# A vision tower with experts: prologue reordered, class folding moved into the first group, expert outputs regrouped through DRAM

## The edit

Prologue: the small vectors, the local key and value weights and their gain row are now issued on the sync queue behind the first group's images instead of on ScalarE's queue, and the second group's first block goes ahead of the class weights. TensorE runs the first two convolution blocks before the local folding; VectorE splits block 1 and block 2 before it folds; the class folding and the class norm are done inside the first group's body.

End: slots are 256 instead of 266 columns, without gaps. The down product has slots on partitions (two halves of 128) and channels along the free axis. Each expert's output is copied by ScalarE, stored to a DRAM tensor, and loaded back as 14 partitions x 18 tiles x 256 into one of two row tensors (`o_first` overlies the first experts' slots, so its loads wait until ten experts have been read; `o_second` lies elsewhere). The last tile's slots come by eight loads of their own. VectorE makes the combine weights during the experts; they are all transposed after the last expert, and then 19 tiles are multiplied, added and stored, with four buffers instead of two.

```diff
-SLOTS = NT * TS
+SLOTS = IMGS * CAP
+LASTS = SLOTS - (NT - 1) * TS
+O_FREE = -(-NT * C // (2 * SLOTS))
...
+        expert_rows = nc.dram_tensor("expert_rows", [E, SLOTS, C], F32, kind="Internal").ap()
...
+        with ExitStack() as stack:
+            o_first = sb("o_first", [P, NT, C])
+        stack = ctx
+        xb = sb("xb", [P, E, 2, SLOTS])
+        with ExitStack() as stack:
+            o_second = sb("o_second", [P, NT, C])
+        stack = ctx
+        o_turned = (o_first, o_second)
...
+            sp.dma_start(col_vectors[:, :, :], a["cols"]).then_inc(fold_in, 16)
+            weight(wkv, "la_wkv", fold_in)
+            row("la_ln_kv_g", fold_in)
+            load(1, 0)
             weight(gwkv, "ga_wkv", class_in)
             row("ga_ln_kv_g", class_in)
             weight(router, "w_router", class_in)
-            load(1, 0)
...
+            def experts_out(e):
+                sp.wait_ge(down_moved, e + 1)
+                sp.dma_start(expert_rows[e, :, :].rearrange("(q p) c -> p q c", p=P), o_sb[:, e % 2, :, :])\
+                    .then_inc(o_out[e % 2], 16)
+            def experts_back(e):
+                sp.wait_ge(o_out[e % 2], 16 * (e // 2 + 1))
+                p = TS * (e % 8)
+                sp.dma_start(o_turned[e // 8][p:p + TS, 0:NT - 1, :],
+                             expert_rows[e, 0:SLOTS - LASTS, :].rearrange("(t s) c -> s t c", s=TS)).then_inc(o_in, 16)
+            def last_back(half):
+                sp.wait_ge(o_cleared, 2)
+                for i in range(LASTS):
+                    sp.dma_start(o_turned[half][i:EH:TS, NT - 1, :], expert_rows[8 * half:8 * half + 8, SLOTS - LASTS + i, :])\
+                        .then_inc(o_last_in, 16)
+            for e in range(E):
+                experts_out(e)
+                if e > 8:
+                    experts_back(e - 1)
+                if O_FREE <= e < O_FREE + 4:
+                    sp.wait_ge(up_done, O_FREE)
+                    experts_back(2 * (e - O_FREE))
+                    experts_back(2 * (e - O_FREE) + 1)
+            experts_back(E - 1)
+            last_back(0)
+            last_back(1)
             for t in range(NT):
                 sp.wait_ge(y_made, t + 1)
                 n = R if t < NT - 1 else LASTR
-                sp.dma_start(out[t * R:t * R + n, :], y_rows[0:n, t % 2, :]).then_inc(out_sem[t % 2], 16)
-            sp.wait_ge(out_sem[0], 16 * ((NT + 1) // 2))
-            sp.wait_ge(out_sem[1], 16 * (NT // 2))
+                sp.dma_start(out[t * R:t * R + n, :], y_rows[0:n, t % 4, :]).then_inc(out_sem[t % 4], 16)
+            for i in range(4):
+                sp.wait_ge(out_sem[i], 16 * len(range(i, NT, 4)))
...
+            pool.wait_ge(disp_done, NT)
+            pool.memset(o_second[:, NT - 1, :], 0.0).then_inc(o_cleared, 1)
+            pool.wait_ge(up_done, O_FREE)
+            pool.memset(o_first[:, NT - 1, :], 0.0).then_inc(o_cleared, 1)
...
+                if not tail:
+                    shift_keys(1, gwk_fold)
...
             split_hi(0, 0)
-            act.wait_ge(fold_in, 48)
-            scale_values(wkv, wv_fold, "la_ln_kv_g")
             split_hi(0, 1)
             conv_move(0, 0, 0)
             conv_move(0, 0, 1)
+            split_hi(0, 2)
+            act.wait_ge(fold_in, 48)
+            scale_values(wkv, wv_fold, "la_ln_kv_g")
             shift_keys(0, wk_fold)
-            split_hi(0, 2)
-            act.wait_ge(class_in, 48)
-            scale_values(gwkv, gwv_fold, "ga_ln_kv_g")
             conv_move(0, 0, 2)
             conv_move(0, 0, 3)
             split_hi(1, 0)
             conv_move(0, 0, 4)
             conv_move(0, 0, 5)
-            shift_keys(1, gwk_fold)
+            act.wait_ge(class_in, 48)
+            scale_values(gwkv, gwv_fold, "ga_ln_kv_g")
             split_hi(1, 1)
...
                 act.wait_ge(down_done, e + 1)
-                for m in range(2):
-                    act.activation(xb[:, m, :, e, :],
-                                   ps[:, 4 + 2 * (e % 2) + m, 0:SLOTS].rearrange("p (t s) -> p t s", t=NT), ACT.Copy)\
-                        .then_inc(down_moved, 1)
-            for t in range(NT):
-                act.wait_ge(outs_turned, t + 1)
-                if t >= 2:
-                    act.wait_ge(y_done, t - 1)
-                act.activation(o_rows[0:EH, t % 2, :, :], ps[0:EH, t % 2, :], ACT.Copy).then_inc(outs_moved, 1)
+                if e >= 2:
+                    act.wait_ge(o_out[e % 2], 16 * (e // 2))
+                act.activation(o_sb[:, e % 2, :, :], ps[:, 4 + e % 2, :].rearrange("p (q c) -> p q c", q=2), ACT.Copy)\
+                    .then_inc(down_moved, 1)
+            for t in range(1, NT, 2):
+                act.wait_ge(comb_turned, t + 1)
+                act.activation(comb_t[0:EH, t, :, :], ps[0:EH, t % 4, 0:C].rearrange("p (k r) -> p k r", k=2)[:, :, 0:R],
+                               ACT.Copy).then_inc(comb_moved[1], 1)
...
+                if first:
+                    pe.wait_ge(pre_v, SQ_DONE)
+                    for m in range(2):
+                        last = pe.matmul(ps[:, 7, 1:2], mean_ones[:, :], small[:, 4 + m:5 + m], start=(m == 0), stop=(m == 1))
+                    last.then_inc(pre, 1)
...
             conv_first()
+            conv_part(0, 2 * NPR, 2 * NPR)
             pe.wait_ge(masks_made, MASKS)
             pe.wait_ge(fold_in, 48)
-            turn_keys(0, wkv)
-            value_bias(0, wkv, "la_ln_kv_b")
-            for m in range(2):
-                last = pe.matmul(ps[:, 5, 0:1], mean_ones[:, :], cols["class_emb"][:, m:m + 1],
-                                 start=(m == 0), stop=(m == 1))
-            last.then_inc(pre, 1)
-            conv_part(0, 2 * NPR, 6)
+            turn_keys(5, wkv)
+            value_bias(ps[:, 4, 0:2], wkv, "la_ln_kv_b")
+            pe.wait_ge(values_scaled, 2)
+            value_means(2, wv_fold)
+            conv_part(0, 4 * NPR, 2 * NPR)
             pe.wait_ge(class_in, 48)
-            turn_keys(1, gwkv)
-            value_bias(1, gwkv, "ga_ln_kv_b")
...
-            pe.wait_ge(values_scaled, 2)
-            value_means(0, wv_fold)
-            conv_part(0, 2 * NPR + 6, 6)
-            pe.wait_ge(values_scaled, 4)
-            value_means(1, gwv_fold)
-            conv_part(0, 2 * NPR + 12, 3 * NPR - 18)
-            pe.wait_ge(pre_v, SQ_DONE)
-            for m in range(2):
-                last = pe.matmul(ps[:, 7, 1:2], mean_ones[:, :], small[:, 4 + m:5 + m], start=(m == 0), stop=(m == 1))
-            last.then_inc(pre, 1)
-            conv_part(0, 5 * NPR - 6, NPR + 6)
...
             turn_window_sums(0, 0)
             conv_part(1, 0, 24)
             turn_red_hat(0)
+            value_bias(ps[:, 6, C:C + 2], gwkv, "ga_ln_kv_b")
+            for m in range(2):
+                pe.matmul(ps[:, 6, C + 2:C + 3], mean_ones[:, :], cols["class_emb"][:, m:m + 1], start=(m == 0), stop=(m == 1))
+            for m in range(2):
+                pe.matmul(ps[:, 6, C + E:C + 2 * E], mean_ones[:, :], router[:, m, :], start=(m == 0), stop=(m == 1))
+            pe.wait_ge(values_scaled, 4)
+            value_means(6, gwv_fold)
...
-                    pe.wait_ge(down_moved, 2 * e - 2)
-                for m in range(2):
-                    last = pe.matmul(ps[:, 4 + 2 * (e % 2) + m, 0:SLOTS], w_proj[:, e, P * m:P * m + P],
-                                     hid[:, e % 2, 1, :], start=True, stop=True)
+                    pe.wait_ge(down_moved, e - 1)
+                for q in range(2):
+                    last = pe.matmul(ps[:, 4 + e % 2, C * q:C * q + C], hid[:, e % 2, 1, P * q:P * q + P],
+                                     w_proj[:, e, :], start=True, stop=True)
                 last.then_inc(down_done, 1)
-            def turn_outs(t):
-                if t == 0:
-                    pe.wait_ge(down_moved, 2 * E)
-                if t >= 2:
-                    pe.wait_ge(outs_moved, t - 1)
+            for t in range(NT):
+                pe.wait_ge(comb_made, t + 1)
+                if t < 4:
+                    pe.wait_ge(hid_done, E)
+                else:
+                    pe.wait_ge(comb_moved[t % 2], t // 2 - 1)
                 for half in range(2):
-                    for m in range(2):
-                        pe.transpose(ps[0:EH, t % 2, C * half + P * m:C * half + P * m + P],
-                                     xb[:, m, t, 8 * half:8 * half + 8, :], ident[:, :])
-                pe.wait_ge(comb_made, t + 1)
-                if t >= 2:
-                    pe.wait_ge(comb_moved, t - 1)
+                    last = pe.transpose(ps[0:EH, t % 4, P * half:P * half + R], comb[0:R, t, 8 * half:8 * half + 8, :, :],
+                                        ident[0:R, 0:R])
+                last.then_inc(comb_turned, 1)
+            pe.wait_ge(down_moved, E)
+            pe.wait_ge(o_in, 16 * E)
+            for t in range(NT):
+                pe.wait_ge(comb_moved[t % 2], t // 2 + 1)
+                if t == NT - 1:
```

(239 more changed lines are left out.)

13 lines of the change are left out of this document (removed).

## The program it belongs to

```python
pe = conv(x, conv_w, stride=14)                    # 128 x 256 x 12 x 12
red = mean of pe over 3x3 windows; win = the nine pixels of each window
q = ln(red) @ la_wq;  k, v = split(ln(win) @ la_wkv)
local = red + softmax(q k / 16) v @ la_proj_w + la_proj_b
gq = ln(class_emb) @ ga_wq;  gk, gv = split(ln(local) @ ga_wkv)
cls = class_emb + softmax(gq gk / 16) gv @ ga_proj_w + ga_proj_b
h = concat(cls_tok, local @ mod_w + mod_b, cls)    # 128 x 18 x 256
n = ln(h); s = n @ n.T per image; h = h + softmax(s, axis=1) @ n
n = ln(h); p = softmax(n @ w_router); the top two experts of each row
slots = two per expert and image, filled in order of rank
o = (silu(slots @ w_gate) * (slots @ w_fc)) @ w_proj     # 16 x 256 x 256
out = h + sum over its two experts of p * o[expert, slot]
```

## Baseline

| | |
|---|---|
| median of 3 runs (lowest, highest) | 747.77 us (743.91, 748.78) |
| the profiled execution, its own time | 743.89 us |
| its span in the trace | 742.4 us |
| TensorE busy, VectorE, ScalarE, GpSimd | 90%, 66%, 52%, 40% |
| TensorE's share of the chain that ended last | 83% |
| stretch 10 to 20 us: TensorE busy, granted clock, DMA | 6.45 us, 1.00, 271 GB/s |
| stretch 20 to 30 us | 6.66 us, 0.73, 259 GB/s |
| stretch 30 to 40 us | 10.00 us, 0.76, 248 GB/s |
| stretch 620 to 640 us (expert weights loaded) | 8.98 us, 0.72, 283 GB/s |
| stretch 670 to 680 us (experts) | 10.00 us, 1.00, 0 GB/s |
| stretch 720 to 730 us (last stage) | 10.00 us, 1.00, 89 GB/s |

### One profiled run, no edit

The page is one execution under the profiler, slowest core; times in us unless marked ns, Lnnn a source line. Parts: engine busy times, 40 slices in busy tenths (PEclk is TensorE's granted clock), DMA queues, the critical chain, the costliest instruction groups (busy, mean ns, idle before and its releaser), DMA issues.

```text
span 742.4 us, 15843 instructions
## 1 busy us (share of the span) xinstructions
PE 670.8 (90%) x5229; PEld 621.7 (84%) x5229; DVE 490.4 (66%) x1590; ACT 382.3 (52%) x793; POOL 294.0 (40%) x217
## 2 busy tenths in 40 slices
PE   2888899999999999999999999999998576189998
PEld 2778799999999999999999999999987455078877
DVE  3585676858677685868668586866776467851156
ACT  2354555555556555555655555565343454673443
POOL 2002644654546564453656445365300344340000
PEclk9799999999999999999999999999999998689999
DMA  9854072442516244251715335170022007400012
GB/s 251 246 163 126 1 205 69 134 124 75 156 42 198 55 143 118 80 143 55 198 39 158 101 97 137 61 198 9 1 74 56 21 16 209 132 1 1 0 48 81
DMA packets 56649, 74.67 MB, mean 101 GB/s; under 512 B 5203, under 2 KB 54055, under 8 KB 56615
## 3 DMA queue, kind: packets, MB, share of 16 engines
q1 hardware_dynamic: 55239, 72.80, 34.9%
q10 hardware_dynamic: 1376, 1.42, 0.7%
HBM read 69.34 MB, written 4.85 MB: 100 GB/s over the span
## 4 chain that ended last, share of the span: by engine, by line
PE 83%; DVE 10%; ACT 2%; DMA 2%; issue 1%; POOL 1%; ACTq 0%; DVEq 0%; POOLq 0%; SPq 0%
PE ps L824 30%; PE ps L983 9%; PE ps L1013 9%; PE ps L975 5%; PE ps L1262 4%; PE ps L865 3%; PE ps L889 2%; PE ps L1305 2%; PE ps L850 2%; PE ps L878 2%; PE ps L1274 2%; PE ps L1180 2%; PE ps L900 2%; PE ps L1286 1%; DMA w_conv<-in_conv_w 1%
## 5 line engine op out<-in xcount | busy, mean ns | idle before, releaser
L467 POOL TENSOR_TENSOR x_lo<-x_raw,x_hi 128x1512 fp32r<-128x1512 f32 (+1 forms) x43 | 149.9, 3486 | 264.9 <-DVE patch L1514 107.3
L824 PE MATMUL ps<-x_hi,w_hi 128*128 128x378 f32 (+1 forms) x564 | 177.7, 359 | 6.2 <-DVE x_hi L1368 3.3
L824 PE MATMUL ps<-x_lo,w_hi 128*128 128x378 f32 (+1 forms) x376 | 129.4, 344 | 0.0
L824 PE MATMUL ps<-x_hi,w_lo 128*128 128x378 f32 (+1 forms) x376 | 129.2, 344 | 0.0
L824 PEld LDWEIGHTS ps<-x_hi,w_hi 128*128 128x128 f32 x564 | 104.5, 192 | 8.5 <-DVE x_hi L1368 3.9
L1610 DVE BATCH_NORM_STATS2 stats<-tok 126x6 f32<-126x256 f32 x160 | 63.1, 420 | 50.5 <-ACT tok L619 50.5
L983 PE MATMUL ps<-qk,pe_t 128*126 128x112 f32 x640 | 82.4, 271 | 0.0
L1013 PE MATMUL ps<-spread,tok 126*128 126x112 f32 (+1 forms) x640 | 77.7, 276 | 2.8 <-DVE spread L1668 2.8
L1013 PEld LDWEIGHTS ps<-spread,tok 126*128 126x128 f32 x640 | 73.8, 192 | 5.8 <-DVE spread L1668 5.6
L983 PEld LDWEIGHTS ps<-qk,pe_t 128*126 128x126 f32 x640 | 76.7, 190 | 0.0
L563 ACT ACTIVATE pe_t<-ps 128x378 f32<-128x378 f32 (+1 forms) x96 | 46.2, 482 | 59.0 <-PE ps L824 59.0
(11 more groups left out here) (295 smaller groups left out, 1219.7 us busy)
## 6 DMA issues: line engine op xcount, KB each, us to landing
x_raw<-in_x SPq DMA_DIRECT2D x32, 756.0 KB
x_raw<-in_x SPq DMA_DIRECT2D x16, 792.0 KB
x_raw<-in_x SPq DMA_DIRECT2D x64, 94.5 KB
x_raw<-in_x SPq DMA_DIRECT2D x32, 112.2 KB
x_raw<-in_x SPq DMA_DIRECT2D x32, 99.0 KB
h_rows<-tower_rows SPq DMA_DIRECT2D x18, 127.0 KB
out_rows<-y_rows SPq DMA_DIRECT2D x18, 126.0 KB
tower_rows<-patch SPq DMA_DIRECT2D x16, 129.0 KB
```

Of the source, the lines that this page charges most:

```text
L467: pool.tensor_tensor(x_lo[:, 0:KFULL, c:c + n], x_raw[:, 0:KFULL, c:c + n], x_hi[:, 0:KFULL, c:c + n].bitcast(F32), ALU.subtract).then_inc ...
L824: mm = pe.matmul(ps[:, m, 0:w], wt[:, k, P * m:P * m + P], xt[:, k, c:c + w], start=(i == 0), stop=(i == NPR - 1))
```

## Expected

TensorE was taken to bound experts and last stage, and in the prologue to wait mainly for VectorE. From 747.8 us, 6 came off for the end and 5 for the prologue: 736.8, predicted as 737 us, range 728 to 748.

## On the chip

New time over old: 1.0321, so slower.

The changed kernel takes 770.67 us (median of 4 runs, 767.70 to 771.05), against 746.10 us in the runs beside it: a ratio of 1.0321 (95% interval 1.0281 to 1.0360). It is slower by 3.2%, where 737 us had been forecast.

What follows compares the result with a forecast made beforehand.

Steps and rivals of the forecast that it cites:

- The step that failed, at the end: From expert 9 on: seven stores and sixteen loads, 5.8 MB, share 15.5 us but need 20.5 at 283 GB/s.
- 3 us were taken off the gain: End: deduction from the gain of 9 us, for stores and loads needing 20.5 us where they share 15.5.
- The strongest way to slower: End: 14-partition loads at half rate, about 30 us, products some 15 us later, near 752 us; slower by over 1% 0.10.
- The narrower slots: Experts: narrower slots take about 1.6 us off, so the last down product ends at 707.9 instead of 709.5 us.
- The transposes of the outputs: Last stage: four output transposes per row tile go, two of the weights stay; about 0.22 us gained each tile.
- 16.5 had been forecast: Last stage: nineteen combine products at 0.87 us each take 16.5 us.
- 6 had been forecast: Experts and last stage: gain of 9 us, with 3 taken off for stores and loads.
- The step that failed in the prologue: Prologue: most of TensorE's waits of 3.3 and 3.4 us should go, images' arrival still limiting; a gain of 5 us.
- The two waits of 3.3 and 3.4 us: Prologue, TensorE: 3.3 us for a block's split behind the folding, 3.4 for window sums behind the class norm; most should go.
- 5 us of gain: Prologue: gain left with images still arriving at 259 GB/s and the moved folding costing TensorE work.
- The moved folding: First body: the folding moved there still costs TensorE work, counted within the prologue's gain of 5 us.

## Looking back

### Why the prediction was wrong

A gain of 11 us was forecast, 737 us; the kernel got about 24.6 us slower (770.67 against 746.10).

**The main cause is the loads of the expert outputs back from DRAM, each into 14 neighbouring partitions.** From the first load to the first combine product the DMA engines were 92% busy and moved 133 GB/s. With the same bytes, pieces, queue and order of issue, but 126 destination partitions (the rows then lie where the combine does not want them; its work is the same), they moved 239 to 259 GB/s and the kernel took 749.4 us; with the 14 partitions laid eight apart they moved 186 to 221 GB/s and it took 756.9 us. From the first expert product to the end of the profiled execution the kernel before took 76.5 us and the changed kernel 96.6; with 126 partitions it was 74.3 us, with the 14 laid eight apart 81.4. So about 20 to 22 us of the loss are the destination's.

- *The step that failed, at the end.* Seven stores and sixteen loads, 5.8 MB (6.0 as the trace counts them), were priced at the 283 GB/s of the weight loads, which go to 128 partitions: 20.5 us, most of it hidden, so that 3 us were taken off the gain. They took 45.5 us. The rate of a transfer of another shape was used for this one. The strongest way to slower named the mechanism (14 partitions at half the rate, stores queueing behind the loads), but its price was 15 us, which put even that case at 752 us, within 1% of the kernel before; slower by over 1% had one chance in ten. In the forecast's plan the products start 48.4 us after the first expert product, or 51.4 with the 3 us taken off; they started after 74.5 us.
- *Why it reached TensorE.* Stores and loads share one queue. A store issued at 716.74 us landed 14.4 us later, behind three loads, where a store with the queue to itself had taken 2.1. ScalarE has two output buffers and waited for it, and the next load waited for the store: eight us per expert replaced 2.6. TensorE's last down product waited 2.9 us, its transposes of the combine weights 13.6 us for ScalarE's copies behind the output copies, and the combine products 9.75 us more: 26 us.
- *What was right there.* The narrower slots gave experts of 2.59 us instead of 2.69. The transposes of the outputs are gone, and in the run with 126 partitions the combine products took 18.3 us behind the loads, where 16.5 had been forecast. But from the first expert product to the end that run took 74.3 us, against 76.3 with the old end under the same prologue: with fast loads the new end gains about 2 us, where 6 had been forecast.
- *The clock.* In the changed kernel the combine products took 19.5 us, not 16.5: after a stretch in which TensorE had worked 19.3 of 45.5 us, its granted clock was 0.87 of the full 2.4 GHz on average.
- *The step that failed in the prologue.* The two waits of 3.3 and 3.4 us did go (0.9 and 0.7 left), but 5 us of gain were booked for them. TensorE then met a wait of 6.1 us: ScalarE splits the second group's blocks ahead of moving a convolution result out of PSUM, and waited 7.0 us for those images. They came no sooner: the DMA moved 285 GB/s from 20 to 30 us and 239 from 30 to 40, and ScalarE began to split their last block at 49.36 us, against 48.35 before. So TensorE's earlier work bought 0.7 us at the local queries' products with the folded key weights.
- *What was missed altogether.* The moved folding was taken to cost TensorE a little. The cost was VectorE's: the class norm stands between the scores and the softmax of the first group. From 74.44 to 80.81 us VectorE worked on it, ScalarE's exponential and its move of a convolution result stood behind it, and TensorE waited 7.7 us where it had waited 1.7. After that wait its granted clock was 0.50 from 82 to 86 us, where the kernel before had 1.00. The group's weighting products (the softmax's weights with the tokens) began 7.8 us late (87.83 against 80.02): 6.1 us by the wait and what led up to it, and 1.7 us by the slower products behind it. With the norm put behind the softmax they began at 80.06, but most of the loss came back later in the group, and the kernel took 767.5 us; with the prologue part alone, end as before, it took 753.4 us against 744.6.

These VectorE operations of the norm and the GpSimd operations beside them in the changed kernel (start us, us, what) show why a chain of 3 us took 6.4:

```profile
75.00 2.20 DVE L1364 TENSOR_TENSOR newton<-small 128x1 f32<-128x1 f32 x1
77.24 0.16 DVE L1366 SCALAR_TENSOR_TENSOR newton<-newton,small 128x1 f32<-128x1 f32 x1
77.43 0.93 DVE L1368 SCALAR_TENSOR_TENSOR small<-newton,small 128x1 f32<-128x1 f32 x1
78.40 0.16 DVE L1364 TENSOR_TENSOR newton<-small 128x1 f32<-128x1 f32 x1
78.59 0.87 DVE L1366 SCALAR_TENSOR_TENSOR newton<-newton,small 128x1 f32<-128x1 f32 x1
```

```profile
73.66 3.53 POOL L517 TENSOR_TENSOR x_lo<-x_raw,x_hi 128x1584 fp32r<-128x1584 f32 x1 [17.07 <-DVE score L1691]
77.33 1.02 POOL L521 TENSOR_TENSOR x_hi<-x_raw,x_hi 64x396 fp32r<-64x396 f32 x1
78.43 1.02 POOL L524 TENSOR_TENSOR x_hi<-x_raw,x_hi 32x396 fp32r<-32x396 f32 x1
```

Three operations of one column took 2.20, 0.93 and 0.87 us instead of 0.16, and ended at 77.20, 78.36 and 79.46 us, each within 0.02 us of the end of a GpSimd operation (77.19, 78.35, 79.45). In the run with the norm behind the softmax, where these GpSimd operations had ended, the same VectorE operations took 0.16 us each. GpSimd's split is released by the scores, at the very moment at which the norm was placed.

What stays open: of the 6.7 us lost ahead of the experts, how much a norm that is wholly out of the way would return was not tried. With it behind the softmax the median fell by 3.1 us and the first expert product came 0.8 us sooner, while two runs with the changed kernel's own prologue had theirs 1.5 us later than it, so these are small against the spread. Stores and loads on separate queues, with the 14 neighbouring partitions kept, were not tried either.

### What to carry to other kernels

Price a transfer by a row of the same shape, destination partitions above all: a load into 14 neighbouring partitions kept the DMA engines busy and moved about half of what a full-width load moved, and laying the 14 partitions eight apart won back about two thirds of what the full width did. When stores and loads that depend on each other share a queue, the slow kind sets the pace of both, and a two-buffer producer stops. When work is moved off a start into "slack", ask of every engine in that stretch what stands behind the new place; here a chain of 3 us, drawn out to 6.4 beside GpSimd, cost TensorE 6 us more of waiting in front of a softmax.

### What the runs showed of the hardware

The same 252 KB loads in 1 KB pieces went at different rates by destination: with the stores beside them 133 GB/s into 14 neighbouring partitions (DMA engines 92% busy), 186 to 221 GB/s into 14 partitions eight apart (72 to 100%), 239 to 259 GB/s into 126 (78 to 88%). That the spacing of the partitions counts, and not only their number, had not been expected. The Trainium skill, "SBUF — State Buffer", section "Door 1: The DMA port swizzle", states that the rate depends on how many of 16 ports the partitions reach, with four neighbours sharing one, and gives 104 GB/s for partitions 0 to 15. By its map 14 neighbours reach four ports, 14 partitions eight apart reach eight, and 126 reach all; the order of the three rates here agrees.

Tiny VectorE operations with two inputs in SBUF ended with a GpSimd operation that ran beside them, after up to 2.2 us instead of 0.16; three other runs with the norm in the same place show 2.2, 0.93 and 0.87 us again. The Trainium skill, "SBUF — State Buffer", section "SBUF: two separate sides", states that a VectorE operation with two SBUF inputs and a GpSimd operation that reads SBUF exclude each other for a whole instruction; the ends within 0.02 us agree with that.
